# Attention in a fused decoder block: the probabilities-times-values product as one float32 matmul

## The diff under test

The transposed probabilities and the values are kept as single float32 tiles, copied from the accumulator by ScalarE. The product is one float32 matmul of 512 columns per slot. VectorE's subtractions for the remainders of both, and their semaphores, are gone; TensorE waits for ScalarE's copies instead.

```diff
-        pT_h = sb(r3, "pT_h", [P, HG * P], F32R)
-        pT_l = sb(r3, "pT_l", [P, HG * P], F32R)
+        pT_s = sb(r3, "pT_s", [P, HG * P])
...
-        ve_h = sb(r3, "ve_h", [P, 2, P], F32R)
-        ve_l = sb(r3, "ve_l", [P, 2, P], F32R)
-        vo_h = sb(r3, "vo_h", [P, B, P], F32R)
-        vo_l = sb(r3, "vo_l", [P, B, P], F32R)
+        ve = sb(r3, "ve", [P, 2, P])
+        vo = sb(r3, "vo", [P, B, P])
...
-                    pe.wait_ge(pT_lod, at(m + 1, BODY, turn))
-                    pe.wait_ge(v_lod, at(value_count(m), VPT, turn))
+                    pe.wait_ge(pT_out, at(m + 1, BODY, turn))
+                    pe.wait_ge(v_out, at(value_count(m), VPT, turn))
                     if m >= 1:
                         pe.wait_ge(o_lod, at(m, BODY, turn))
-                    three(pe, ps[:, 5, :], *values_of(m), pT_h[:], pT_l[:], True, True).then_inc(pv, 1)
+                    pe.matmul(ps[:, 5, :], values_of(m), pT_s[:], start=True, stop=True).then_inc(pv, 1)
...
-            def split_p(m, turn):
+            def take_p(m, turn):
...
-                act.copy(pT_h[:], ps[:, 4, :]).then_inc(pT_hid, 1)
+                act.copy(pT_s[:], ps[:, 4, :]).then_inc(pT_out, 1)
...
-                    act.copy(values_of(n)[0], ps[:, 7, 0:P])
-                    act.copy(values_of(n + B)[0], ps[:, 7, P:2 * P]).then_inc(v_hid, 1)
+                    act.copy(values_of(n), ps[:, 7, 0:P])
+                    act.copy(values_of(n + B), ps[:, 7, P:2 * P]).then_inc(v_out, 1)
...
-            def split_p(m, turn):
-
-                dve.wait_ge(pT_hid, at(m + 1, BODY, turn))
-                dve.tensor_tensor(pT_l[:], ps[:, 4, :], f(pT_h[:]), ALU.subtract).then_inc(pT_lod, 1)
-
...
-                if makes_values(n):
-                    dve.wait_ge(v_hid, at(value_count(n), VPT, turn))
-                    for i in range(2):
-                        hi, lo = values_of(n + B * i)
-                        last = dve.tensor_tensor(lo, ps[:, 7, i * P:(i + 1) * P], f(hi), ALU.subtract)
-                    last.then_inc(v_lod, 1)
```

More of the change, by code:

```diff
@@ L243, in decoder_block @@
                                                     sem("expd"), sem("recd"), sem("normd"))
-        pT, pT_hid, pT_lod = sem("pT"), sem("pT_hid"), sem("pT_lod")
-        vmm, v_hid, v_lod = sem("vmm"), sem("v_hid"), sem("v_lod")
+        pT, pT_out = sem("pT"), sem("pT_out")
+        vmm, v_out = sem("vmm"), sem("v_out")
         pv, o_hid, o_lod = sem("pv"), sem("o_hid"), sem("o_lod")
@@ L303, in values_of @@
             b = n % B
-            return (vo_h[:, b, :], vo_l[:, b, :]) if n // B % 2 else (ve_h[:, b % 2, :], ve_l[:, b % 2, :])
+            return vo[:, b, :] if n // B % 2 else ve[:, b % 2, :]
         def makes_values(n):
@@ L516, in slot @@
                     if n >= 2:
-                        pe.wait_ge(pT_lod, at(n - 1, BODY, turn))
+                        pe.wait_ge(pT_out, at(n - 1, BODY, turn))
                     for h in range(HG):
@@ L539, in slot @@
                     if n >= 1:
-                        pe.wait_ge(v_lod, at(value_count(n) - 1, VPT, turn))
+                        pe.wait_ge(v_out, at(value_count(n) - 1, VPT, turn))
                     cols = slice(b * S, (b + 1) * S)
@@ L773, in slot @@
                 if 1 <= n <= SLOTS:
-                    split_p(n - 1, turn)
+                    take_p(n - 1, turn)
                 if n >= TAIL + 3:
@@ L1070, in slot @@
                     rope(t, turn)
-                if 1 <= n <= SLOTS:
-                    split_p(n - 1, turn)
                 if n >= TAIL + 2:
```

## What the kernel has to compute

```python
q = (query @ wq)...                      # 32 heads of 128, rotated
k = (key @ wk)...; v = (value @ wv)...   # 8 heads of 128, each shared by 4 query heads
raw = jnp.einsum('bhqd,bhkd->bhqk', q, k) / scale
attn = jax.nn.softmax(masked, axis=-1)
out = jnp.einsum('bhqk,bhkd->bhqd', attn, v)
return out @ wo
```

## Baseline

| | |
|---|---|
| measured time, median of 3 runs | 753.72 us (752.88 to 753.75) |
| span of the profiled execution | 750.8 us |
| TensorE matmul busy | 710.5 us (95%) |
| TensorE weight load busy (overlaps) | 584.9 us (78%) |
| VectorE busy | 594.1 us (79%) |
| GpSimd busy | 458.8 us (61%) |
| ScalarE busy | 348.9 us (46%) |

### One profiled run, no edit

The page is one execution under the profiler, slowest core; times in us unless marked ns, Lnnn a source line. Parts: engine busy times, 40 slices in busy tenths (PEclk is TensorE's granted clock), DMA queues, the critical chain, the costliest instruction groups (busy, mean ns, idle before and its releaser), DMA issues. The chain is left out here.

```text
span 750.8 us, 12089 instructions
## 1 busy us (share of the span) xinstructions
PE 710.5 (95%) x3624; PEld 584.9 (78%) x3624; DVE 594.1 (79%) x1432; ACT 348.9 (46%) x967; POOL 458.8 (61%) x363
## 2 busy tenths in 40 slices
PE   7899899999999999999999999999999998878896
PEld 5567788888888888887888888878888877655674
DVE  6877877778896777787967777888777789999976
ACT  4652345354545444445444445445444457634431
POOL 1788656565766464756755566677565546566642
PEclk9999999999999999999999999999999999999999
DMA  8532110111121010101100110021000051000011
GB/s 302 161 96 76 37 30 29 29 42 29 44 59 41 22 34 14 56 28 56 42 29 28 28 42 28 28 70 42 29 29 1 1 161 31 1 0 1 0 57 56
DMA packets 19631, 35.51 MB, mean 47 GB/s; under 512 B 2635, under 2 KB 3659, under 8 KB 19587
## 3 DMA queue, kind: packets, MB, share of 16 engines
q1 hardware_dynamic: 19587, 35.01, 15.4%
HBM read 32.91 MB, written 2.10 MB: 47 GB/s over the span
## 5 line engine op out<-in xcount | busy, mean ns | idle before, releaser
L1277 POOL TENSOR_TENSOR pr<-pr,rc 128x512 f32<-128x512 f32 x64 | 66.6, 1041 | 189.0 <-DVE rc L1082 189.0
L740 ACT CAST pT_h<-ps 128x512 fp32r<-128x512 f32 x64 | 37.6, 587 | 164.7 <-PE ps L519 164.7
L1244 POOL TENSOR_TENSOR qs<-qr,qs 128x640 fp32r<-128x640 f32 x64 | 100.5, 1570 | 21.8 <-ACT qs L726 21.5
L265 PE MATMUL ps<-wo_h,o_h 128*128 128x512 f32 x256 | 106.6, 416 | 6.0 <-DVE o_l L1036 6.0
L780 ACT ACTIVATE pr<-pr,nmx 128x128 f32<-128x128 f32 x256 | 99.8, 393 | 24.5 <-DVE nmx L1065 24.5
L1239 POOL TENSOR_TENSOR qr<-qr,rot 128x512 f32<-128x512 f32 x80 | 102.8, 1293 | 7.6 <-DVE rot L962 7.5
L265 PE MATMUL ps<-xT_h,wq_h 128*128 128x512 f32 x256 | 102.5, 400 | 0.8 <-DVE rot L962 0.6
L267 PE MATMUL ps<-xT_h,wq_l 128*128 128x512 f32 x256 | 100.4, 392 | 0.0
L267 PE MATMUL ps<-wo_h,o_l 128*128 128x512 f32 x256 | 100.3, 392 | 0.0
L266 PE MATMUL ps<-wo_l,o_h 128*128 128x512 f32 x256 | 100.3, 392 | 0.0
L266 PE MATMUL ps<-xT_l,wq_h 128*128 128x512 f32 x256 | 100.2, 391 | 0.0
(11 more groups left out here) (166 smaller groups left out, 1825.3 us busy)
## 6 DMA issues: line engine op xcount, KB each, us to landing
stg<-in_stream SPq DMA_DIRECT2D x96, 256.0 KB, 2.6
xres<-in_x SPq DMA_DIRECT2D x8, 256.0 KB, 7.1
out<-ost SPq DMA_DIRECT2D x8, 256.0 KB, 2.0
spm<-in_spmask SPq DMA_DIRECT2D x1, 1024.0 KB, 8.3
g_raw<-in_w1q SPq DMA_DIRECT2D x1, 688.0 KB, 4.4
g_raw<-in_w3q SPq DMA_DIRECT2D x1, 688.0 KB, 6.6
bg_raw<-in_bg_rows SPq DMA_DIRECT2D x1, 516.0 KB, 8.0
bu_raw<-in_bu_rows SPq DMA_DIRECT2D x1, 516.0 KB, 9.8
```

The costliest lines, as they stand in the source:

```text
L265: pe.matmul(dst, a_hi, b_hi, start=first, stop=False)
L1244: pool.tensor_tensor(qs[:, :, 1, :], qr[:, (n // 4) % 2, :, (n % 4) * P:(n % 4 + 1) * P], f(qs[:, :, 0, :]), ALU.subtract).then_inc(q_lo, 1)
L1277: pool.tensor_tensor(pr[:, n % 2], pr[:, n % 2], rc[:, n % 2, :].rearrange("p (h a) -> p h a", a=1) .to_broadcast([P, HG, P]), ALU.mult).t ...
```

## Expected

The prediction took TensorE to bound the kernel where the change acts. It summed 753.7 us, plus 14 for the dearer float32 product in 64 slots, minus 2 for waits given back, to about 766 us, between 758 and 775.

## On the chip

Slower: a run takes 0.63% more time than it did.

The changed kernel took 758.4 us (median, 757.65 to 758.71) against 753.74 us before (752.88 to 754.1): a ratio of 1.0063, 95% interval 1.0048 to 1.0077, so 4.7 us slower. The forecast was 766 us, between 758 and 775: the direction holds and the median lies inside the range by 0.4 us, but the loss is 4.7 us where some 12 us were foretold.

What follows compares the result with a forecast made beforehand.

Steps and rivals of the forecast that it cites:

- TensorE bounds the kernel, so the sign follows from TensorE: Middle of the attention slots: TensorE busy 139.16 of 140 us, VectorE 110.05; relief of VectorE alone worth almost nothing; slower 0.90.
- The float32 product as four times a rounded matmul: Product in each slot: float32 needs four partial products of 0.23 us, 0.92 us against 0.70, so 0.22 us more.
- Paid 64 times: Attention slots: whatever is added to TensorE in a slot counts 64 times, 0.22 us each, 14 us in all.
- About 2 us of waits given back by VectorE: TensorE's waits for VectorE's output half (5.8 us in ten) and idle time at 550 to 660 us: about 2 us returned.
- the stretch that the prediction had named: From 550 to 660 us, where TensorE is idle for 5.8 of 110 us; part of the basis for 2 us back.
- The way to the other side, float32 at the rate of the transposes: Product in each slot: 0.60 us for 512 columns against 0.70, 6 us less, about 746 us with waits; chance of faster 0.08.
- All three terms of the sum: Over the attention slots: 0.22 us more per product, paid 64 times (14 us), less about 2 us of waits given back.

## Review

### Why the prediction had the right sign and too large a loss

The attention runs as 64 slots, one for each group of four query heads and each sequence, and each slot has one such product. The main cause of the result: the float32 matmul of 512 columns holds TensorE longer than the three rounded ones that it replaces, by 0.14 us in a slot that makes values and by 0.19 us in one that doesn't, in the 47 of 64 slots in which the trace shows no wait of TensorE. That is 7.66 us in the trace. The float32 product alone, with VectorE still making the remainders, made the kernel 1.12% slower (760.83 against 752.74 us). VectorE's lighter load takes part of it back, and 4.7 us are left.

- **TensorE bounds the kernel, so the sign follows from TensorE: right for these 47 slots.** With VectorE relieved of 53 us of work and three matmuls kept (the remainders' part of the product left out), none of them changed by more than 0.01 us, and the kernel gained 1.6 us (ratio 0.9979, 0.9961 to 0.9996). A busy share of 79% on VectorE was no limit there.
- **The float32 product as four times a rounded matmul, 0.92 us, or 0.22 us more than three: too dear; this step failed.** The float32 matmul takes 0.84 to 0.87 us (0.70 + 0.14 in a slot with values, 0.68 + 0.19 in one without). A rounded one takes 0.23 us for 512 columns; the float32 one is recorded in two halves of 0.43 us, each below twice 0.23. With four rounded matmuls in its place a slot grew by 0.23 us, with the float32 one by 0.14 or 0.19. At the measured price 64 slots would have cost 10.6 us, not 14. The Trainium skill, in "FP8 and Floating Point Precision", section "TensorE Precision Notes", says that true FP32 makes four passes through the array; four passes of 512 columns at the granted full clock (1.00, 2.4 GHz), if a column takes one clock pulse, are an estimated 0.853 us, and the trace agrees with 0.84 to 0.87. No run here counts the passes; that there are four fits the time and isn't shown.
- **Paid 64 times: the other step that failed.** It was paid in 47 slots. In the last six, where no projections are left, TensorE waits for VectorE and GpSimd in any case: the float32 product with the remainders kept added 0.03 us in all six together. In six more, at the ends of the groups that make no values, TensorE waited for VectorE's remainder of the output (0.45 us in one of them). VectorE took 8.32 us for each slot there, against TensorE's 7.56, and took no less without the subtractions, as it then waited longer for ScalarE's exponentials (1.72 us in place of 1.13). So that wait is not due to the removed subtractions (0.52 us without them), and the longer product took its time off it. With VectorE's work all in place these six slots came out 0.63 us shorter, as TensorE reached the wait later, by what the slots ahead of it had paid. The other five are the first three slots and the two behind the turns of the loop. So the product alone came to 7.2 us at the last slot, not 10.6.
- **About 2 us of waits given back by VectorE: right in kind, too small.** At the last slot the float32 kernel with the remainders kept stood 2.9 us behind the one without them (7.18 less 4.31); 0.4 us of this had come about before the first copy of the probabilities, which came between 90.31 and 91.69 us in the five traces and followed none of the changes. By the measured ratios it is 3.7 us (1.0112 less 1.0063), an estimated 2 us either way. It came from places that the prediction had not reckoned with: 1.2 us behind two turns of the loop, where in the kernel before VectorE stood still (for 2.5 us at the first) and TensorE then waited for it (0.70 us there), and 0.4 us in the second and third slots; 0.8 us more came in the last six, in the stretch that the prediction had named.
- **The way to the other side, float32 at the rate of the transposes (0.60 us for 512 columns): did not happen.** The 0.60 us was read as the time that four transposes hold TensorE, but it is their recorded duration; from start to start they hold it for 0.35 us, before and after the change. Measured as the three rounded matmuls were, that side would have been 0.35 us less in each slot, an estimated 22 us in 64, and not 6. The product took 0.84 to 0.87 us.

Together: 14 us foretold; 10.6 by the measured price; 7.2 by the slots that pay; 4.3 with VectorE's relief at the last slot, 4.8 at the end of the span. All three terms of the sum were off, each towards too large a loss, so that the median still fell inside the range is owed to the range's width and not to the sum. How the last 0.5 us behind the slots comes about was not tried, nor was what of the relief is due to the probabilities' remainder and what to the values'.

### What to carry to other kernels

Where one engine has no gaps, price a change on that engine first, by the distance from start to start and not by recorded durations, and take the count of stages that pay from the trace: the distance between two equal marks of successive stages, before and after, shows at once which stages pay, which hide the cost, and which give back. A stage with a wait left in it can absorb a longer instruction free of charge, whoever caused the wait: here six slots hid the longer product in such waits, which also took back 0.63 us of what the slots ahead of them had paid. Work taken from an engine off the critical path was worth here only what its rare stops (behind a loop's turn, at the start and at the end) had pushed onto the other; elsewhere the freed time became a longer wait of that engine.

### What the runs showed that was not expected

- A float32 matmul of 512 columns costs 0.84 to 0.87 us, less than four rounded ones (0.91 to 0.93 by the growth of the slots), and is recorded as two matmuls of 0.43 us; the two weight loads that follow it each have 0.24 us of idle time under "issue" before them.
- VectorE stood still for 2.50 us at a turn of the loop with nothing recorded to wait for, and TensorE waited 0.70 us for what VectorE made next. In the changed kernel, where VectorE had slack ahead of it, it stopped for 0.99 us and no wait of TensorE is recorded.
- With its subtraction gone, VectorE took the same 8.32 us for a slot at the ends of the groups without values: its wait for ScalarE's exponentials grew from 1.13 to 1.72 us.
